# A four-layer graph kernel: input and adjacency loaded in both orientations, and a new interleaving of its stages

## The edit

The host also passes `x` and `adj` with rows and columns exchanged, as two more inputs. Layer 0 splits the exchanged input straight from SBUF: ScalarE rounds the high part and VectorE subtracts it. GpSimd casts the exchanged adjacency straight into the mask's tile. The stages `a_x_t` and `g_adj_t` leave TensorE, and `g_adj_t` leaves VectorE. Each graph is loaded with one more transfer of 256 KB and one of 64 KB. In the preparation of the weights, `A_w` is loaded behind `attn` and transposed behind the products that use `attn`, and the loads are counted on more semaphores. The order tables are all written anew.

```diff
 ORDER = {
     "PE": [
-        ("b_values_1", 2), ("g_ha_2_0", 1), ("g_ha_1_1", 1), ("b_out", 2), ("g_ha_2_1", 1), ("g_ha_3_1", 1),
-        ("g_ha_3_0", 1), ("g_hf", 1), ("g_ha_t", 1), ("g_gate_x", 1), ("d_x_t", 2), ("g_gate", 1), ("a_x_t", 0),
-        ("d_q", 2), ("d_k", 2), ("d_v", 2), ("d_scores_0", 2), ("d_scores_1", 2), ("a_k", 0), ("a_v", 0), ("a_q", 0),
-        ("d_probs_0", 2), ("d_probs_1", 2), ("a_scores_0", 0), ("d_probs_2", 2), ("d_probs_3", 2), ("a_scores_1", 0),
...
-        ("b_q", 1), ("g_x_t", 0), ("g_adj_t", 0), ("b_sem", 1), ("g_wh_0", 0), ("g_z_0", 0), ("g_wh_1", 0),
...
+        ("b_m", 2), ("b_k", 2), ("b_q", 2), ("g_x_t", 1), ("b_sem", 2), ("g_wh_0", 1), ("g_z_0", 1), ("g_wh_1", 1),
...
+        ("g_ha_3_0", 1), ("g_hf", 1), ("g_ha_t", 1), ("d_x_t", 2), ("g_gate_x", 1), ("g_gate", 1), ("d_q", 2),
+        ("d_k", 2), ("d_v", 2), ("d_scores_0", 2), ("d_scores_1", 2), ("a_q", 0), ("a_k", 0), ("d_probs_0", 2),
+        ("d_probs_1", 2), ("a_v", 0), ("a_scores_0", 0), ("d_probs_2", 2), ("a_scores_1", 0), ("d_probs_3", 2),
...
     ],
...
+        x_t_in, x_t_loaded = sb("x_t_in", [P, T, NODES]), signal("x_t_loaded", 16)
+        adj_t_in, adj_t_loaded = sb("adj_t_in", [P, T, NODES], U8), signal("adj_t_loaded", 16)
...
-        W.a_w = b32(0, 4).rearrange("p h t n -> p (h t n)").rearrange("p (t n) -> p t n", t=T)
+        W.a_w = plain(0, 4).rearrange("p h t n -> p (h t n)").rearrange("p (t n) -> p t n", t=T)
...
-        loads_g = [(W.w[:, h, :, :], rows(d["L1_gnn_W"][h])) for h in range(HG)] + whole((W.a_w, "L1_gnn_A_w"))
+        loads_g = [(W.w[:, h, :, :], rows(d["L1_gnn_W"][h])) for h in range(HG)]
+        loads_h = whole((W.a_w, "L1_gnn_A_w"))
         loads_a = [(W.attn[:, h, :, :], rows(d["L1_gnn_attn"][h])) for h in range(HG)]
-        loads_a += [(W.bw[:, :, h], column(d["L1_gnn_bW"][h])) for h in range(HG)]
-        loads_a += whole((W.fc, "L1_gnn_fc_w"), (W.g1, "L1_gnn_g1_w"), (W.g2, "L1_gnn_g2_w"))
+        loads_f = whole((W.fc, "L1_gnn_fc_w"), (W.g2, "L1_gnn_g2_w"), (W.g1, "L1_gnn_g1_w"))
+        loads_f += [(W.bw[:, :, h], column(d["L1_gnn_bW"][h])) for h in range(HG)]
...
             pe.wait_ge(wg_loaded, 16 * len(loads_g))
             for h in range(HG):
                 step(lambda b: pe_transpose_rows(pe, b, W.w[:, h, :, :], C.ident))
-            for cc in range(HG):
-                step(lambda b: pe_transpose_rows(pe, b, W.a_w[:, :, cc * DIM:(cc + 1) * DIM], C.ident))
             pe.wait_ge(wa_loaded, 16 * len(loads_a))
             for h in range(HG):
                 r_done = step(lambda b: mm_pairs(b, W.attn[:, h, :, :], lambda kc: W.w[:, h, kc, :]))
             for h in range(HG):
                 step(lambda b: mm_pairs(b, W.w[:, h, :, :], lambda kc: W.r[:, h, kc, :]), needs=r_done)
+            pe.wait_ge(wh_loaded, 16 * len(loads_h))
+            for cc in range(HG):
+                step(lambda b: pe_transpose_rows(pe, b, W.a_w[:, :, cc * DIM:(cc + 1) * DIM], C.ident))
+            pe.wait_ge(wf_loaded, 16 * len(loads_f))
...
             def load_a(g):
                 if later(g):
+                    sp.wait_ge(A.x_t_sb.sem, A.x_t_sb.all(g - 1))
+                apart(sp)
+                sp.dma_start(x_t_in[:, :, :], d["x_t"][g].rearrange("(t p) n -> p t n", p=P)).then_inc(x_t_loaded.sem, 16)
+                if later(g):
                     sp.wait_ge(A.x_bias.sem, A.x_bias.all(g - 1))
-                if later(g):
-                    sp.wait_ge(A.x_t_psum.sem, A.x_t_psum.all(g - 1))
...
+            def load_t(g):
+                if later(g):
+                    sp.wait_ge(G.adj_sb.sem, G.adj_sb.all(g - 1))
+                apart(sp)
+                sp.dma_start(adj_t_in[:, :, :], d["adj_t"][g].rearrange("(t p) n -> p t n", p=P)).then_inc(adj_t_loaded.sem, 16)
...
-            def g_adj_t(g):
-                pe.wait_ge(G.adj_bf_ready.sem, G.adj_bf_ready.at(g))
-                adj_bank = BA[3][:, 0:NODES].bitcast(BF16)
-                for mt in range(T):
-                    for nt in range(T):
-                        last = pe.transpose(adj_bank[:, mt * NODES + nt * P:mt * NODES + (nt + 1) * P],
-                                            G.adj_bf[:, nt, mt * P:(mt + 1) * P], C.ident_bf[:, :])
-                last.then_inc(G.adj_psum.sem, 1)
...
             def slot_a(stage, g):                                   # TensorE
-                if stage == "a_x_t":
-                    pe.wait_ge(x_loaded.sem, x_loaded.all(g))
-                    if later(g):
-                        pe.wait_ge(G.diff.sem, G.diff.all(g - 1))
-                elif stage in ("a_q", "a_k", "a_v"):
+                if stage in ("a_q", "a_k", "a_v"):
...
             def slot_a(stage, g):                                   # ScalarE
-                if stage.startswith("a_"):
+                if stage == "a_x_t":
+                    act.wait_ge(x_t_loaded.sem, x_t_loaded.all(g))
+                    if later(g):
+                        act.wait_ge(G.p_psum.sem, G.p_psum.all(g - 1))
+                    act.activation(A.xt[0], x_t_in[:, :, :], ACT.Copy).then_inc(A.x_t_hi.sem, 1)
+                elif stage.startswith("a_"):
...
             def slot_a(stage, g):                                   # VectorE
-                if stage.startswith("a_"):
+                if stage == "a_x_t":
+                    dve.wait_ge(A.x_t_hi.sem, A.x_t_hi.at(g))
+                    dve.tensor_tensor(A.xt[1], x_t_in[:, :, :], A.xt[0].bitcast(F32), ALU.subtract).then_inc(A.x_t_sb.sem, 1)
+                elif stage.startswith("a_"):
                     a_slot(stage[2:], g)
-                elif stage == "g_adj_t":
-                    if later(g):
-                        dve.wait_ge(G.a_f.sem, G.a_f.all(g - 1))
-                    dve.wait_ge(G.adj_psum.sem, G.adj_psum.at(g))
-                    dve.tensor_copy(G.adj_t[:, :, :], BA[3][:, 0:NODES].bitcast(BF16).rearrange("p (a n) -> p a n", n=NODES))\
-                        .then_inc(G.adj_sb.sem, 1)
...
                 elif stage == "g_adj":                              # GpSimd
-                    pool.wait_ge(adj_a_loaded.sem, adj_a_loaded.all(g))
+                    pool.wait_ge(adj_t_loaded.sem, adj_t_loaded.all(g))
                     if later(g):
-                        pool.wait_ge(G.adj_psum.sem, G.adj_psum.all(g - 1))
+                        pool.wait_ge(G.a_f.sem, G.a_f.all(g - 1))
                     apart(pool)
-                    pool.tensor_copy(G.adj_bf[:, :, :], adj_a[:, :, :]).then_inc(G.adj_bf_ready.sem, 1)
+                    pool.tensor_copy(G.adj_t[:, :, :], adj_t_in[:, :, :]).then_inc(G.adj_sb.sem, 1)
...
+    for name in ("x", "adj"):
+        a = np.ascontiguousarray(np.swapaxes(inputs[name], 1, 2))
+        arrays[f"in_{name}_t"] = a
+        dram[f"{name}_t"] = nc.dram_tensor(f"in_{name}_t", a.shape, mybir.dt.from_np(a.dtype), kind="ExternalInput").ap()
```

More of the change, by code:

```diff
@@ L65 @@
     ],
     "ACT": [
[4 rows of a table removed]
-        ("b_copy_4", 3), ("g_p_3", 2), ("b_relu_1", 3), ("g_ha", 2), ("g_ha_t", 2), ("d_x_t", 3), ("a_x_t", 1),
[3 rows of a table removed]
-        ("g_x_t", 1), ("b_q", 2), ("g_z_0", 1), ("b_k", 2), ("b_unit_t", 2), ("g_z_1", 1), ("g_wh_0", 1),
[3 rows of a table added]
+        ("g_p_3", 2), ("b_relu_1", 3), ("a_x_t", 1), ("g_ha", 2), ("g_ha_t", 2), ("d_x_t", 3), ("g_gate", 2),
[3 rows of a table added]
+        ("g_x_t", 1), ("g_z_0", 1), ("b_q", 2), ("b_k", 2), ("b_unit_t", 2), ("g_z_1", 1), ("g_s_0", 1),
+        ("g_wh_0", 1), ("b_exps_0", 2), ("g_a_0", 1), ("b_exps_1", 2), ("g_z_2", 1), ("b_exps_2", 2), ("g_wh_1", 1),
@@ L89 @@
-        ("g_wh_1", 1), ("g_z_1", 1), ("b_mask_0", 2), ("b_mask_1", 2), ("b_mask_2", 2), ("b_mask_3", 2), ("g_a_0", 1),
-        ("g_z_2", 1), ("b_cut_0", 2), ("b_cut_1", 2),
[3 rows of a table added]
+        ("b_factors", 3), ("b_copy_7", 3), ("g_p_3", 2), ("b_scale", 3), ("b_sum", 3), ("b_stats", 3),
+        ("b_norm_out", 3), ("a_x_t", 1), ("g_ha_t", 2), ("d_x_t", 3), ("g_diff", 2), ("g_gate", 2), ("g_mix", 2),
[3 rows of a table added]
+        ("a_probs_1", 1), ("a_probs_3", 1), ("d_o_copy", 3), ("b_x_t", 2), ("a_o_copy", 1), ("d_sum", 3),
@@ L91 @@
+        ("a_sum", 1), ("a_stats", 1), ("b_m", 2), ("a_norm_out", 1), ("b_square", 2), ("g_x_t", 1), ("d_stats", 3),
[3 rows of a table added]
     ],
     "POOL": [
[L93 to L96, removed]
+        ("d_mask", 3), ("g_wh_2", 2), ("g_a_2", 2), ("b_keep", 3), ("g_wh_3", 2), ("a_mask", 1), ("g_a_3", 2),
@@ L97 @@
+        ("b_sums", 3), ("b_rstd", 3), ("d_bias", 3), ("g_x_ha", 2), ("a_bias", 1), ("g_rstd", 2), ("a_rstd", 1),
+        ("b_inorm", 2), ("g_adj", 1), ("b_mask", 2), ("d_rstd", 3), ("g_wh_0", 1), ("g_a_0", 1), ("g_a_1", 1),
+        ("g_wh_1", 1),
     ],
@@ new lines @@
+        ("a_values_0", 0), ("a_values_1", 0), ("w_sem", 0), ("a_out", 0), ("w_col_w", 0), ("g_x_t", 0), ("g_wh_0", 0),
[3 rows of a table added]
```

(136 more changed lines are left out.)

97 lines of the change are left out of this document (8 added, 89 removed), and 251 rows, old and new, of tables (DRAIN, FILL, ORDER).

## The computation

```python
def _layernorm(x, axis=-1, eps=1e-05):
    m = jnp.mean(x, axis=axis, keepdims=True)
    v = jnp.var(x, axis=axis, keepdims=True)
    return (x - m) / jnp.sqrt(v + eps)

# layers 0 and 3: masked attention, 4 heads of 64
q = split_heads(x @ Wq); k = split_heads(x @ Wk); v = split_heads(x @ Wv)
sim = jnp.einsum('bhid,bhjd->bhij', q, k) * scale
sim = jnp.where(adjacency_mask[:, None, :, :], sim, neg)
attn = jax.nn.softmax(sim, axis=-1)
out = jnp.einsum('bhij,bhjd->bhid', attn, v)        # then @ Wo + bo

# layer 1: bilinear scores, 4 heads of 256, and a gate
Wh = jnp.einsum('bni,hoi->bhno', h, W) + bW[None, :, None, :]
e = jnp.einsum('bhno,hop->bhnp', Wh, attn)
scores = jnp.einsum('bhnp,bhmp->bhnm', e, Wh)
A_mat = jnp.tanh(jnp.where(adj[:, None, :, :], scores, 0.0))
hp = jax.nn.relu(jnp.einsum('bhnm,bhmo->bhno', A_mat, Wh))
cat = jnp.transpose(hp, (0, 2, 1, 3)).reshape(hp.shape[0], hp.shape[2], -1)
ha = cat @ A_w.T
hf = h @ fc_w.T
coeff = jax.nn.sigmoid(hf @ g1_w.T + ha @ g2_w.T + gbias)
return hf * coeff + ha * (1.0 - coeff)

# layer 2: 8 heads of 32, softmax cut where the cosine of the nodes is small

x = _layernorm(x + _L0_gnn_ref(x, adj, ...), axis=-1)
x = _layernorm(x + _L1_gnn_ref(x, adj, ...), axis=-1)
x = _layernorm(x + _L2_gnn_ref(x, adj, ...), axis=-1)
x = _layernorm(x + _L3_gnn_ref(x, adj, ...), axis=-1)
```

## The kernel as it stood

| | us |
|---|---|
| time, median of 3 executions | 2612.17 (2611.11 to 2615.91) |
| time of the profiled execution | 2615.28 |
| its span on the profiler | 2613.5 |
| TensorE busy (matmul) | 2549.5 (98%) |
| TensorE weight load busy | 2283.8 (87%) |
| VectorE busy | 2006.1 (77%) |
| ScalarE busy | 1394.8 (53%) |
| GpSimd busy | 915.9 (35%) |
| mean granted TensorE clock | 0.991 of full speed |

### One profiled run, no edit

The page is one execution under the profiler, slowest core; times in us unless marked ns, Lnnn a source line. Parts: engine busy times, 40 slices in busy tenths (PEclk is TensorE's granted clock), DMA queues, the critical chain, the costliest instruction groups (busy, mean ns, idle before and its releaser), DMA issues.

```text
span 2613.5 us, 62943 instructions
## 1 busy us (share of the span) xinstructions
PE 2549.5 (98%) x21905; PEld 2283.8 (87%) x21905; DVE 2006.1 (77%) x6661; ACT 1394.8 (53%) x3893; POOL 915.9 (35%) x987
## 2 busy tenths in 40 slices
PE   7999999999999999999999999999999999999996
PEld 6888888898888898888898888898888899888885
DVE  3567878877877877878777877877877777877865
ACT  2355555655555655555655555555554555554553
POOL 3233333343333343333343333343333344333331
PEclk8999999999999999999999999999999999999998
DMA  4000000000000000000000000000000000000000
GB/s 136 7 1 12 11 11 0 10 10 10 10 10 0 10 10 10 10 10 0 10 10 10 10 10 4 6 10 10 10 10 9 1 10 10 10 10 1 11 6 9
DMA packets 44490, 29.90 MB, mean 11 GB/s; under 512 B 21264, under 2 KB 44048, under 8 KB 44432
## 3 DMA queue, kind: packets, MB, share of 16 engines
q1 hardware_dynamic: 44432, 29.13, 3.8%
HBM read 20.73 MB, written 8.39 MB: 11 GB/s over the span
## 4 chain that ended last, share of the span: by engine, by line
PE 83%; ACT 4%; DVE 3%; issue 1%; POOL 0%; DVEq 0%; ACTq 0%; POOLq 0%
PE bank L471 21%; PE bank L473 19%; PE bank L472 19%; ACT arena L603 4%; PE bank L1439 4%; PE bank L528 4%; PE bank L537 3%; PE bank L460 3%; PE bank L1429 3%; PE bank L548 2%; PE bank L1419 2%; PE bank L1450 2%; DVE arena L687 1%; DVE b L644 0%; DVE arena L644 0%
## 5 line engine op out<-in xcount | busy, mean ns | idle before, releaser
L402 POOL TENSOR_SCALAR l_ve<-l_mv 128x2 f32<-128x2 f32 x128 | 28.7, 225 | 1031.6 <-DVE l_mv L387 1031.4
L471 PE MATMUL bank<-arena_r 128*128 128x256 f32 x1024 | 303.7, 297 | 1.7 <-DVE g_c L1663 1.5
L1590 ACT ACTIVATE b<-b,s_sh 128x256 f32<-128x256 f32 x496 | 246.8, 503 | 89.1 <-DVE s_sh L644 89.1
L473 PE MATMUL bank<-arena_r 128*128 128x256 f32 x1024 | 289.5, 283 | 0.0
L472 PE MATMUL bank<-arena_r 128*128 128x256 f32 x1024 | 289.3, 282 | 0.0
L1868 POOL TENSOR_TENSOR arena_r<-a,arena_r 128x512 fp32r<-128x512 f32 x128 | 166.0, 1297 | 334.6 <-ACT arena_r L1531 334.6
L1863 POOL TENSOR_TENSOR arena_r<-a,arena_r 128x512 fp32r<-128x512 f32 x128 | 166.2, 1298 | 161.0 <-ACT arena_r L1537 160.7
L471 PEld LDWEIGHTS bank<-arena_r 128*128 128x128 f32 x1024 | 194.8, 190 | 24.1 <-issue 21.8
L1759 DVE SCALAR_TENSOR_TENSOR b<-bank,b 128x256 f32<-128x256 f32 x496 | 184.8, 420 | 32.0 <-ACT b L1590 25.9
L472 PEld LDWEIGHTS bank<-arena_r 128*128 128x128 f32 x1024 | 195.8, 191 | 0.0
L473 PEld LDWEIGHTS bank<-arena_r 128*128 128x128 f32 x1024 | 195.4, 191 | 0.0
(11 more groups left out here) (304 smaller groups left out, 9098.5 us busy)
## 6 DMA issues: line engine op xcount, KB each, us to landing
x_in<-in_x SPq DMA_DIRECT2D x32, 256.0 KB, 2.8
out<-x SPq DMA_DIRECT2D x32, 256.0 KB, 2.1
adj_a<-in_adj SPq DMA_DIRECT2D x32, 64.0 KB, 2.5
adj_b<-in_adj SPq DMA_DIRECT2D x32, 64.0 KB, 1.9
a<-in_L_gnn_W SPq DMA_DIRECT2D x4, 256.0 KB, 3.4
b<-in_L_gnn_A_w SPq DMA_DIRECT2D x1, 1024.0 KB, 7.6
arena<-in_L_gnn_attn SPq DMA_DIRECT2D x4, 256.0 KB, 7.0
g_b_wh<-in_L_gnn_bW SPq DMA_DIRECT2D x1, 512.0 KB, 8.8
```

The lines of the kernel that those rows point to most:

```text
L471: pe.matmul(out, w[0], x[0], start=first, stop=False)
L473: return pe.matmul(out, w[1], x[0], start=False, stop=last)
L1590: last = act.activation(R.e[h // QUAD][:, n, it, :], R.e[h // QUAD][:, n, it, :], ACT.Exp, bias=S.sh[:, it, h:h + 1], scale=-1.0, accum_ou ...
```

## Forecast, written ahead of the run

The prediction took TensorE to bound the loop and summed 2612 - 20 (transposes) - 3 (new sequences) - 3 (start) = 2586 us. It forecast 2587 us, range 2572 to 2603, with chances 0.90 faster, 0.05 same, 0.05 slower.

## On the chip

New time over old: 0.9983, so close to no change.

The changed kernel takes 2608.91 us (median of 18 executions, 2607.39 to 2613.48), the kernel before on the same chips 2614.97 us (18 executions, 2610.72 to 2617.92). The medians lie 6.1 us apart. The ratio of the runs is 0.9983, with a 95% interval of 0.9976 to 0.9989: faster by 0.17%, or 4.4 us, where 25 us were forecast. The profiled execution took 2608.1 us.

The account below looks back on a forecast made before the run.

Parts of the forecast that it names:

- what leaves TensorE's list leaves the time: In the loop: TensorE, busy 398.2 of 400 us, is the bound, so removed work shortens the time; 20 us over 32 graphs.
- the eight transposes at 0.62 us per graph: TensorE per graph: adjacency's four 0.19 us, input's four 0.35, and 0.08 in the first product behind; 20 us over 32 graphs.
- what the other engines gain or lose would not show: VectorE, ScalarE and GpSimd, busy 317.7, 220.3 and 145.4 of 400 us: their changes should not lengthen the bound.
- The idle time: TensorE in the loop: new sequences can take at most the remaining idle time, 1.8 us in 400, some 11 in all.
- 3 us of idle time won: Layer 0's transposes wait 9.7 us for softmax scaling; scalings without GpSimd beside them shorten this, counted at 3 us.
- The forecast's way to the slower side: Rewritten tables fit worse: 1 us more idle per loop turn adds 30 us, giving 2618 us; chance of slower 0.05.
- its own sum, 2586: Whole kernel: 2612 - 20 (transposes) - 3 (sequences) - 3 (start) = 2586 us.
- The start: Weight preparation: TensorE waited 10.5 us for `A_w`; with it behind `attn`, begins about 3 us earlier and keeps that.

## Afterwards

### Why the prediction was wrong

**The step that failed: what leaves TensorE's list leaves the time.** The prediction took TensorE, busy for 398.2 of 400 us, as the bound of the loop and counted the eight transposes at 0.62 us per graph. Their size was a little too small (0.44 us for the input's and 0.28 us for the adjacency's, 0.72 together, by the steps between starts). But with the same order of stages and the transposes taken out the turn stayed where it was, 78.07 us against 78.05, and the kernel took 2612.6 us, a ratio of 0.9994 (0.9984 to 1.0003). This is the main cause of the result: the transposes stood in front of points at which TensorE needs something from the other engines, or would soon need it, and their time came back as waits at just those points, 0.61 us per turn of it by the steps, and 0.07 more in the slower step right behind the wait of the first Wh product (0.23 us instead of 0.16). Two further steps cancel, one 0.07 longer behind the wait for layer 3's split input and a later one 0.08 shorter, and the last 0.06 were not placed.

Two places take nearly all of it:

- The adjacency's transposes filled the time in which ScalarE and VectorE round and subtract layer 1's transposed input (0.61 and 0.70 us). Without them a wait of 0.23 us stands in front of the first Wh product, in the old sequences and in the changed kernel alike. Put back into the changed kernel, they cost 0.13 us per turn and not 0.28.
- The input's transposes stand behind the gate product. Without them TensorE came to the next stages earlier and waited 0.10 us for layer 3's split input and 0.22 us for VectorE's copy of layer 3's V, so it had 0.05 us left of 0.44 where layer 0's products begin. VectorE takes 5.45 us, 0.17 of them idle, from the gate product to the end of that copy.

The wait for V has a second cause beside the missing transposes. Before, VectorE came to that copy first and waited 0.20 us for TensorE. With the transposes gone and the old order kept, its sum of layer 1 on the way there (two inputs in SBUF) took 1.07 us instead of 0.69, beside a GpSimd stage that had grown as well. The prediction held that what the other engines gain or lose would not show. Without these 0.38 us VectorE would have been ready for the copy 4.38 us behind the start of the gate's addition and not 4.76. TensorE's V, which came at 4.82 before, would have been due at about 4.55 (an estimate: 0.44 earlier, with 0.10 us of wait and 0.07 in the slower step behind it), so VectorE would again have been first, as before, where TensorE waited nothing. So about 0.22 of the 0.61 us is the price of two engines in each other's way; this is worked out from durations, as no run changed the collision alone.

In the new sequences this place is open: the split of the input stands ahead of the gate, VectorE's two instructions behind it (the gate's mixing step and the sum) take 0.69 us each, and VectorE again waits for TensorE in front of the copy of V (0.23 us). There the input's transposes, put back with the split behind the gate, cost their whole 0.44 us.

**The idle time was read wrong.** The prediction held that waits could be at most the idle time, 1.8 us in 400, or 0.35 us per turn. By the steps between starts they are 1.01 us per turn before. A matmul is shown with 0.28 us and starts every 0.12, so 0.16 us of each wait are covered by a duration. The Trainium skill warns of the measure: "Perfetto Trace Analysis", in "Identifying the Most-Contended Engine", says that matmul busy time is not a good measure of how close a kernel is to the roofline, because pipelined instructions look smaller in the trace. This trace agrees on the measure: 98% busy before and 97% after, with 1.0 and 1.4 us of waits in a turn of 78 us. It differs on the reason: here a product looks larger than it costs, 0.28 us for a step of 0.12.

**The new sequences were sized at 3 us of idle time won, and that was the wrong term.** They are where the loop's gain comes from, but only together with the removal. The kernel before, given the new sequences with its transposes kept and GpSimd's cast early enough, took 78.44 us per turn, 0.39 more than with the old ones (2631.1 us, ratio 1.0062, 1.0045 to 1.0079; about half of that lies before graph 3). The changed kernel takes 77.87. So taking the transposes out is worth 0.57 us per turn in the new sequences (0.44 for the input's, 0.13 for the adjacency's) and nothing in the old ones, and of those 0.57 the sequences themselves cost 0.39, which leaves 0.18. The forecast's way to the slower side, tables that fit worse, was there, then, and was outweighed. That kernel's stages around the transposes were placed by hand, so its 0.39 holds for this placing. The forecast of 2587 us is also 1 us above its own sum, 2586, with no reason given.

The 3 us were to come from VectorE's scalings of the softmax. Something of that kind did happen: VectorE's normalisation of x went from 468 to 410 ns, its mixing step (L1724 before, L1725 after) from 964 to 707 ns, and the wait for the softmax scaling from 0.66 to 0.57 us per turn in steps, 0.09 us or some 3 us over the kernel. But the new sequences brought other waits (0.20 us in front of layer 3's transposes).

**The start was right for its first step only.** TensorE begins 3.5 us earlier (the wait for the weights is 7.0 us instead of 10.5), and the first Wh product of graph 0 comes 4.3 us earlier, but at graph 3 nothing of it is left. With the old filling sequences the same start was worth 5.8 us at graph 3, so the new filling sequences lose it. Part or all of it may be TensorE's clock. Over the first 280 us it was granted at 0.96 of full speed before, at 0.94 in the changed kernel and at 0.97 with the old sequences in it: 20, 34 and 17 us at 1.2 GHz by the trace's clock record, the rest at 2.4. The 17 us more at half the clock are up to 8.5 us of TensorE's time (an estimate), and at graph 3 the new filling sequences are 6.1 us behind the old ones. One such stretch lies between 120 and 160 us, granted at 1.00 before and 0.91 after; in the 40 us ahead of it TensorE was busy for 38.3 before and 37.8 after. No run separated the clock from the sequences. The end gained 2.9 us, which was not forecast.

**Could the freed time be had in the old sequences?** One attempt failed, but it shows where. With layer 0's split moved ahead of the gate, which only the removal allows, VectorE's sum took 0.69 us again, the waits for V and for layer 3's split input went, and the 0.39 us that they had cost was not taken up by any later wait. But the split of the gate's operand came late, a step of 0.74 us in front of the gate product instead of 0.14, and the turn was 78.21 us. So 0.39 us were won at one place and 0.60 lost at another, by VectorE's order and not by the removal. Whether another order has the one without the other was not tried.

### What to carry to other kernels

- An engine that is 98% busy by the profile need not set the time. Where instructions overlap, read the steps from start to start: a step longer than its kind's ordinary one is a wait, even with no idle time beside it.
- Before work is taken off such an engine, look for what stands behind it: the next instruction that waits for another engine, and how long that one's chain is from where it was released (here 2.1 us from transposes to Wh product). Work in the shadow of such a chain is free or nearly so, and removing it leaves a wait in its place (here 0.23 us for 0.28 us of transposes).
- Look also at what replaces the work: an input read from SBUF in place of PSUM changes which of the other engines collide, and a slower instruction of theirs can hold back the engine that was relieved (here 0.38 us longer, and a wait of 0.22).
- A removal and a new order are to be measured apart and together: here per turn of the loop the removal alone gave nothing (+0.02 us of 78), the new order alone +0.39 us, and both together -0.18 us.
